# Reordering TensorE's work in a two-layer perceiver kernel: first tile, solve tiles, gate and up products, two weight units

### What is the reference?

```python
s = where(strict, einsum('bihd,bjhd->bhij', k, k) * scale, -inf)   # key scores
p = softmax(s)
beta = hidden_states @ Wb + bb
A = p * beta + eye(T)
u = solve_triangular(A, v, lower=True)                             # T = 32, five doubling steps
sc = where(causal, einsum('bihd,bjhd->bhij', q, k) * scale, -inf)  # query scores
o = einsum('bhij,bhjd->bihd', softmax(sc), u) @ Wo
# feed-forward: weights rounded to fp8
y = ((silu(x @ gate * gate_scale) * (x @ up * up_scale)) @ down) * down_scale
```

### What does the change do?

Six edits. In every solve tile but the last, TensorE does eight instead of four output products between the third and the fourth solve step, and the query scores (`score_qk`) after the fourth step instead of before it; VectorE does its third weight quarter ahead of the causal shift. The beta projection multiplies high and low activations with both weight parts side by side: eight products 32 wide for twelve 16 wide, and one more small addition on VectorE. In the last solve tile the second and third gate/up group go between solve steps 1 and 2 and steps 2 and 3, and the fourth is cut in two halves around the transposition of the output. The first tile's attention goes ahead of the next tile's key and value projections. Units up2 and down0 change places in the order of loading and quantising.

```diff
-("up0", QUANT, (3,)), ("up1", QUANT, (4,)), ("down0", QUANT, (5,)), ("up2", QUANT, (13,)),
+("up0", QUANT, (3,)), ("up1", QUANT, (4,)), ("up2", QUANT, (5,)), ("down0", QUANT, (13,)),
...
+        def gu_bank(n):
+            return {2: B_T, 3: B_V}.get(n, GU_BANKS[n % 4])
...
# VectorE, beta
-                    nc.vector.tensor_tensor(beta[:, g % 2, :], ps[:, B_O, 0:NH], small_bc[:, 0, :],
+                    step(nc.vector.tensor_tensor(beta[:, g % 2, :], ps[:, B_O, 0:NH], small_bc[:, 0, :], ALU.add))
+                    nc.vector.tensor_tensor(beta[:, g % 2, :], beta[:, g % 2, :], ps[:, B_O, NH:2 * NH],
                                             ALU.add).then_inc(beta_ready, 1)
...
# VectorE, a0_slot
                 solve_step(g, 3)
+                if not last_solve(g):
+                    quarter_beside_solve(g, 2)
                 causal_shift(g)
...
-                quarter_beside_solve(g, 2)
                 solve_step(g, 4)
...
# TensorE, beta_project
-                    yield from mm3(ps[:, B_O, 0:NH], lambda k: a_hi[:, g % 2, k, :], lambda k: a_lo[:, g % 2, k, :],
-                                   lambda k: beta_w[:, 0, k, :], lambda k: beta_w[:, 1, k, :], KT, beta_mm)
+                    for k in range(KT):
+                        for part in (a_hi, a_lo):
+                            last = nc.tensor.matmul(ps[:, B_O, 0:2 * NH].rearrange("p (a n) -> p a n", a=2),
+                                                    part[:, g % 2, k, :], beta_w[:, :, k, :],
+                                                    start=(k == 0 and part is a_hi), stop=(k == KT - 1 and part is a_lo))
...
# TensorE, a0_slot
                 if last_solve(g):
                     gate_up(0, 0)
-                    gate_up(0, 1)
...
                 solve_step(g, 0)
                 o_transpose(g - 1)
                 if g > A0[0]:
                     issue(k, 8)
+                if last_solve(g):
+                    gate_up(0, 1)
                 solve_step(g, 1)
                 issue(k)
                 issue(beta_project(g + 1))
                 if last_solve(g):
-                    issue(y, 4)
+                    gate_up(0, 2)
                 solve_step(g, 2)
-                issue(y, 4)
+                issue(y, 5 if last_solve(g) else 8)
+                solve_step(g, 3)
+                issue(y, 2)
                 score_qk(g)
-                solve_step(g, 3)
                 qk_transpose(g + 1)
...
# TensorE, slot
                 o_transpose(g - 1)
+                if g == 0:
+                    attend(g)
                 issue(k_project(g + 1))
...
-                if is_attn(g) and not attends_late(g) and g != 3 * TILES:
+                if is_attn(g) and not attends_late(g) and g not in (0, 3 * TILES):
                     attend(g)
...
# TensorE, behind the last solve tile
             attend(2 * TILES - 1)
-            gate_up(0, 2)
+            gate_up(0, 3, (0,))
             o_transpose(2 * TILES - 1)
-            gate_up(0, 3)
+            gate_up(0, 3, (1,))
             issue(out_project(2 * TILES - 1))
```

More of the change, by code:

```diff
@@ L89 @@
 FP8_MAX = 240.0
-BESIDE_SOLVE = [(name, i) for name in ("gate0", "gate1", "gate2", "up0", "up1", "down0") for i in range(QUARTERS)]
+BESIDE_SOLVE = [(name, i) for name in ("gate0", "gate1", "gate2", "up0", "up1", "up2") for i in range(QUARTERS)]
 BESIDE_SOLVE_FROM, BESIDE_SOLVE_PLACES = TILES, 3
-BESIDE_F0 = [(name, i) for name in ("up2", "down1", "down2") for i in range(QUARTERS)]
+BESIDE_F0 = [(name, i) for name in ("down0", "down1", "down2") for i in range(QUARTERS)]
 BEHIND_SCORES = {"a0k": 1, "a0v": 2, "a0o": 3, "gate0": 4, "gate1": 5, "a1k": 25, "a1v": 26, "a1o": 27, "sign": 28}
-BEHIND_SOLVE = {"gate2": 9, "up0": 10, "up1": 12, "down0": 13, "up2": 14}
+BEHIND_SOLVE = {"gate2": 9, "up0": 10, "up1": 12, "up2": 13, "down0": 14}
 BETA_AT = 0
@@ L350, in slots_free @@
                 eng.wait_ge(y_mm, TILES)
+            elif name == "up2":
+                eng.wait_ge(q_mm, 2 * TILES)
             elif name == "down0":
-                eng.wait_ge(q_mm, 2 * TILES)
+                eng.wait_ge(score_mm, 2 * TILES)
             elif name[:4] == "down" or name == "x1q":
                 eng.wait_ge(v_mm, 2 * TILES)
-            elif name == "up2":
-                eng.wait_ge(score_mm, 2 * TILES)
             elif name == "x1kv":
@@ L732, in _ @@
                             act.wait_ge(fused, n - 1)
-                        nc.scalar.activation(ex[:, m % 2, 0:CHUNK * P], ps[:, GU_BANKS[n % 4], 0:CHUNK * P], ACT.Silu,
+                        nc.scalar.activation(ex[:, m % 2, 0:CHUNK * P], ps[:, gu_bank(n), 0:CHUNK * P], ACT.Silu,
                                              scale=gu_scale[:, 0, m:m + 1]).then_inc(silu_ready, 1)
@@ L1191, in _ @@
                         nc.vector.scalar_tensor_tensor(
-                            out=sc[:, m % 2, 0:CHUNK * P], in0=ps[:, GU_BANKS[n % 4], CHUNK * P:2 * CHUNK * P],
+                            out=sc[:, m % 2, 0:CHUNK * P], in0=ps[:, gu_bank(n), CHUNK * P:2 * CHUNK * P],
                             scalar=gu_scale[:, 1, m:m + 1], in1=ex[:, m % 2, 0:CHUNK * P], op0=ALU.mult,
@@ L1344, in beta_project @@
                     pe.wait_ge(o_ready, a - 1)
-                    yield from mm3(ps[:, B_O, 0:NH], lambda k: a_hi[:, g % 2, k, :], lambda k: a_lo[:, g % 2, k, :],
-                                   lambda k: beta_w[:, 0, k, :], lambda k: beta_w[:, 1, k, :], KT, beta_mm)
+                    for k in range(KT):
[3 more added lines that the diff above has]
+                                                    start=(k == 0 and part is a_hi), stop=(k == KT - 1 and part is a_lo))
+                            if k == KT - 1 and part is a_lo:
+                                last.then_inc(beta_mm, 1)
+                            yield
             def alpha_sums():
@@ L1611, in _, with gate_up @@
             pe.wait_ge(consts_loaded, 16)
-            def gate_up(c, m):
+            def gate_up(c, m, halves=(0, 1)):
                 n = c * MT + m
-                bank = GU_BANKS[n % 4]
+                bank = gu_bank(n)
                 if n == 0:
@@ L1618, in gate_up @@
                 elif n == 2:
+                    pe.wait_ge(o_lo_ready, 2 * TILES - 1)
+                elif n == 3:
                     pe.wait_ge(shifted, 2 * TILES)
-                elif n == 3:
+                elif n == 7:
                     pe.wait_ge(o_ready, 2 * TILES)
                 if n >= 4:
-                    pe.wait_ge(fused, n - 3)
+                    pe.wait_ge(fused, 4 if n == 6 else n - 3)
                 if m == 0:
                     pe.wait_ge(a_ready, 2 * TILES + CHUNK * (c + 1))
-                for half, which in enumerate(("gate", "up")):
+                for half in halves:
+                    which = ("gate", "up")[half]
                     unit = UNIT[which + str(m // 4)]
@@ L1635, in gate_up @@
                                 start=(k == 0 and j == 0), stop=(k == KT - 1 and j == 1))
-                last.then_inc(gu_mm, 1)
+                if half:
+                    last.then_inc(gu_mm, 1)
             def down(c, i, ms):
```

### What did one profiled run look like?

The page is one execution under the profiler, slowest core; times in us unless marked ns, Lnnn a source line. Parts: engine busy times, 40 slices in busy tenths (PEclk is TensorE's granted clock), DMA queues, the critical chain, the costliest instruction groups (busy, mean ns, idle before and its releaser), DMA issues.

```text
span 717.4 us, 34021 instructions
## 1 busy us (share of the span) xinstructions
PE 686.3 (96%) x15588; PEld 576.6 (80%) x15588; DVE 539.1 (75%) x1031; ACT 280.8 (39%) x504; POOL 112.3 (16%) x201
## 2 busy tenths in 40 slices
PE   7899998999999899997999999999999999999997
PEld 6787887787887787785989999997887787888875
DVE  5999866788888776886595454557999876777776
ACT  5534324535535525344393433443543211122112
POOL 3312121120120210200001010111220411232114
PEclk9999999999999999999899999999999999999999
DMA  9432100002200101020130030011330000000001
GB/s 304 125 104 91 62 7 3 7 5 63 63 5 4 46 20 62 5 62 5 60 119 30 1 132 1 5 59 32 102 124 7 3 4 3 3 3 17 16 17 74
DMA packets 16653, 33.31 MB, mean 46 GB/s; under 512 B 2048, under 2 KB 2176, under 8 KB 16512
## 3 DMA queue, kind: packets, MB, share of 16 engines
q1 hardware_dynamic: 15856, 29.95, 12.5%
q0 software_dynamic: 512, 1.05, 0.8%
q10 hardware_dynamic: 144, 0.15, 0.1%
HBM read 29.05 MB, written 2.10 MB: 43 GB/s over the span
## 4 chain that ended last, share of the span: by engine, by line
PE 90%; issue 3%; DVE 3%; ACT 1%; DMA 1%; POOL 1%; SPq 0%; DVEq 0%; ACTq 0%; POOLq 0%
PE ps L1236 15%; PE ps L1238 14%; PE ps L1240 14%; PE ps L1632 12%; PE ps L1383 10%; PE ps L1469 9%; PE ps L1646 6%; PE ps L1270 3%; PE ps L1404 2%; PE ps L1443 2%; PE ps L1371 2%; PE ps L1414 1%; DMA xres<-x 1%; ACT kT_bd L621 0%; DVE stats L837 0%
## 5 line engine op out<-in xcount | busy, mean ns | idle before, releaser
L1236 PE MATMUL ps<-wt,a_hi 128*128 128x512 f32 x252 | 104.1, 413 | 0.7 <-issue 0.7
L1238 PE MATMUL ps<-wt,a_hi 128*128 128x512 f32 x252 | 101.5, 403 | 0.0
L1240 PE MATMUL ps<-wt,a_lo 128*128 128x512 f32 x252 | 100.8, 400 | 0.0
L1469 PEld LDWEIGHTS ps<-solve 32*32 32x32 f32 (+2 forms) x5120 | 65.4, 105 | 24.2 <-issue 21.0
L1469 PE MATMUL ps<-solve 32*32 32x64 f32 (+3 forms) x5120 | 73.3, 207 | 11.3 <-issue 10.0
L1632 PE MATMUL ps<-a_hi,wt 128*128 128x256 f32 x320 | 79.4, 288 | 0.6 <-issue 0.3
L1632 PE MATMUL ps<-a_lo,wt 128*128 128x256 f32 x320 | 79.0, 283 | 0.0
L487 POOL TENSOR_SCALAR norm<-mean_var 128x1 f32<-128x1 f32 x48 | 11.9, 249 | 426.4 <-DVE mean_var L838 426.0
L577 ACT ACTIVATE ex<-sc 128x512 f32<-128x512 f32 x32 | 20.2, 632 | 117.3 <-DVE sc L859 117.2
L1632 PEld LDWEIGHTS ps<-a_hi,wt 128*128 128x128 f32 x320 | 61.2, 191 | 1.1 <-DVE sc L1191 0.5
L1632 PEld LDWEIGHTS ps<-a_lo,wt 128*128 128x128 f32 x320 | 61.6, 192 | 0.2
(11 more groups left out here) (136 smaller groups left out, 1451.3 us busy)
## 6 DMA issues: line engine op xcount, KB each, us to landing
raw<-gate_w SPq DMA_DIRECT2D x3, 1024.0 KB, 5.2
raw<-up_w SPq DMA_DIRECT2D x3, 1024.0 KB, 5.4
raw<-down_w SPq DMA_DIRECT2D x3, 1024.0 KB, 5.5
raw<-a_wqkv SPq DMA_DIRECT2D x3, 1024.0 KB, 5.0
raw<-x_wo SPq DMA_DIRECT2D x2, 1024.0 KB, 6.3
raw<-a_wo SPq DMA_DIRECT2D x2, 1024.0 KB, 5.4
out<-xres SPq DMA_DIRECT2D x8, 256.0 KB, 2.0
xres<-x SPq DMA_DIRECT2D x1, 1280.0 KB, 10.8
```

Of the source, the lines that this page charges most:

```text
L1236: nc.tensor.matmul(dst, hi(k), w_hi_of(k), start=(k == 0), stop=False)
L1238: nc.tensor.matmul(dst, hi(k), w_lo_of(k), start=False, stop=False)
L1240: last = nc.tensor.matmul(dst, lo(k), w_hi_of(k), start=False, stop=(k == nk - 1))
L1469: last = nc.tensor.matmul(solve_out[rows, h, 0:n], LT[used, S * h:S * (h + 1)], LU[used, h, 0:n], start=True, stop=True)
```

### How long did it take before?

| | |
|---|---|
| median of three runs | 722.79 us |
| profiled execution: time / span | 719.57 / 717.4 us |
| TensorE products / weight loads busy | 686.3 us (96%) / 576.6 us (80%) |
| VectorE, ScalarE, GpSimd busy | 539.1, 280.8, 112.3 us |
| TensorE idle, 140 to 320 us (nine stretches of 20 us) | 7.6 us |
| TensorE idle, 320 to 360 us (last solve tile, start of f0) | 5.9 us |
| granted clock, mean; 20 to 40 us; 340 to 360 us | 0.989; 0.91; 0.83 |

### What was expected?

TensorE, busy 96% of the span, was taken as the bound. Savings of 3.6 (beta), 1.5 (third up unit), 2.5 (last tile), about 1 (first tile) and 2.5 us (seven other tiles) made 11 us: 711.5 us, range 704 to 719.

### What happened to the run time?

Slower: a run takes 0.81% more time than it did.

The changed kernel takes 728.04 us (median of seven runs, 723.16 to 731.18) beside 722.34 us for the kernel before on the same chip (718.22 to 726.57): a ratio of 1.0081, 95% interval 1.0046 to 1.0115. It is slower by about 5.8 us. The profiled execution took 730.35 us (span 728.5), where that of before took 719.57 (span 717.4), so the two traces are further apart, 11.1 us, than the medians; single executions scatter by some 8 us. TensorE's granted clock is part of that: its mean was 0.982 in the trace after and 0.989 in the trace before. What is lacking of full speed, the span times one less the mean, comes to 13.1 and 7.9 us, an estimate from these numbers; over all seven executions of the changed kernel the median is 0.987, so much of these 5 us belongs to the one execution that was profiled.

What follows compares the result with a forecast made beforehand.

Steps and rivals of the forecast that it cites:

- First tile: First tile of the first stage: TensorE's gap of 1.97 us was to fall by about 1 us.
- Beta: Beta projection, eight products for twelve: 0.45 us saved in each of eight tiles, 3.6 us in all.
- Eight output products between the solve steps: Seven other solve tiles: output products ahead of the fourth step, scores behind, fill gaps by about a third, 2.5 us.
- The feared delay of the value projection: Seven solve tiles: later query scores delay VectorE's shift and value projection over 1.5 us each; about 725 us.
- Last solve tile and third up unit: Last solve tile: gate and up products fill gaps, 2.5 us net; third up unit ready earlier removes a 1.5 us wait.
- the strongest way to the other side: Solve tiles: later query scores turn 11 us saved into small loss, about 725 us; slower by over 1% had 0.08.

### Why was the prediction wrong?

The forecast was 711.5 us, 11 us saved; the change lost 5.8 us (ratio 1.0081). Main cause: TensorE stands still longer at two places in the first stage, in stops that wait for nothing the trace shows and that lie at fixed counts of instructions. By the ratios to the kernel before, moving the first tile's attention costs about 3.5 us (with it undone the ratio falls from 1.0081 to 1.0032; alone in the old kernel it costs 0.63%, 4.5 us). The shorter beta projection brings a stop of 2.2 to 2.8 us and a spell of low clock at the end of the first stage, 3.4 us (four idle products that restore the places of the instructions behind them: 1.0032 to 0.9985; some of that may be gained elsewhere, as the mean granted clock of all executions rose from 0.986 to 0.991). With both taken away the rest of the change is worth 0.15%, 1 us, which can't be told from nothing.

**First tile: forecast 1 us saved, measured 6.6 us lost in the trace. This step failed.** I read the stop of 1.97 us in the second tile's scores as one that earlier attention would shorten. That stop went, but one of 2.27 us came 127 products ahead of its place, inside the first attention. Counted from a stop of 0.24 us at 17 to 18 us, the stops of 0.9 us or more up to 44 us lie 31 to 32, 159, 286 or 412 products on in the traces of all eight kernels, and the one at the end of the stage lies 2184 products on in each of the three that have it. So the places stay, some 127 products apart in the first stretch, and the order sets what stands there and what waits behind it. In the first tile that is the next tile's key and value products, 4.8 us later than before (25.14 us for 20.30), and with them the value copy on ScalarE, the weight preparation and the first output on VectorE (another 1.60 us of waiting). From 20 to 44 us TensorE is idle 6.7 us for 2.1, and the granted clock fell to its lower level twice, before only once.

Order and load are both needed for the loss. A 1 MB weight load ran up to the stop (416 GB/s from 20 to 21 us, 33 from 22 to 23). With it issued behind the attention and the order kept, the changed kernel took 722.88 us (ratio 1.0022) and the attention ran unbroken; in the kernel before, the attention moved only to behind the key and value products took 721.01 us, where ahead of them it took 725.16. My first explanation, the order alone, fell with the former. How the load makes the stop longer is not shown: the stop of 1.97 us before began at 23.76 us with the DMA engines busy 4% from 22 to 24 us, so it takes no load for a stop.

**Beta: forecast 0.45 us in each of eight tiles; the products did shrink, the time did not.** In the solve tiles eight take 0.89 us where twelve took 1.33. In the seven solve periods (first to last key scores of the solve tiles) the beta products take 3.0 us less, a stop of 0.5 us among them left out, but the periods take 203.42 us for 201.75, and 201.2 to 202.4 us in three other kernels with the new beta (199.2 and 201.3 in two more with the old beta and solve order). Stops rose from 10.0 to 11.3 us, and the mean granted clock of the periods fell from 0.99 to 0.98. I had named the supply of instructions in one tile and then summed TensorE's work as if it alone set the pace in all of them. In the kernel before, 16 KB of instructions came 3.95 us apart on average from 203 to 246.5 us, and adding 280 products by cutting wide ones in two, with no column more, lengthened the seven periods by 6.85 us. So instructions have a price of their own there; that they set the whole pace is likely but not shown, since TensorE's work fills some 95% of the same time.

The Trainium skill, "Runtime: NRT & Kernel Launch", section "Instruction fetch mechanics", says that instructions are refilled in 16 KiB blocks of 256 by the engine's own DMA queue while the current block runs. The trace agrees on the size: stops in the last solve tile before lie about 128 products, each with its weight load, apart, and 123 transfers of the instruction queue moved 2.02 MB. The page calls the cost of a boundary "mostly hidden"; here stops of 1 to 2.8 us were not, and the measurement decides.

**Eight output products between the solve steps: forecast 2.5 us from a third of the gaps; nothing.** The marked stops in the seven periods are 10.0 us before, 11.3 after, and 10.6 to 10.9 in the three other kernels with the new order. Moving wide products within a tile leaves the number of instructions per tile as it was. The feared delay of the value projection by the later query scores did not show either: the stops that wait for another engine are 1.18 us of these in both traces. (I had put such a delay at more than 1.5 us in each of seven tiles and the time then at about 725 us; 1.5 us in each give about 722, and 725 takes 2 us in each.)

**Last solve tile and third up unit: forecast 2.5 and 1.5 us; 1.55 us together in the trace.** The stretch from the last key scores to the first down product is 59.07 us before and 57.52 after, but 57.4 to 59.1 us in four kernels with the old order and 55.5 to 59.4 in four with the new, so no gain is shown. The times given for the gaps there are where TensorE goes on, not where the gaps begin; the distances between them stand. The wait of 1.5 us for the third up unit is gone and a wait of 2.22 us for VectorE's gate/up results stands in its place. VectorE had itself waited 0.96 us for ScalarE, and ScalarE 0.75 us for a layer norm's numbers from GpSimd; what sets the pace there was not tested.

The sign was wrong, and the strongest way to the other side was wrong in kind too: I looked for it in the solve tiles, the loss lay in the stage ahead of them.

### What carries over to other kernels?

When a stop inside a run of small products has no releaser, count the products between stops: if the number is constant, here 126 to 128, the stops belong to the instruction stream. Their places go by the count, whatever the order, and not every place shows a stop each time; so before a reordering ask what will stand at each place and behind it, and what the DMA engines carry then. Removing a few instructions can cost more than it saves by what it shifts behind them; a few idle ones can be tried as a cheap test. Where such a supply is nearly full, price a change by its instructions as well as by its busy time.

### What was not expected of the hardware?

- Four products more made the kernel 3.0 us faster (722.5 to 719.48 us; 3.4 by the ratios): the transfer of the next 16 KB of instructions came at 96 to 98 us instead of 102 to 104, and a stop of 2.79 us was gone.
- A stop in the instruction stream can hang on a bulk load: 2.27 us right behind a load at 416 GB/s, none at that place with the load issued later. Stops come without one too: in the kernel before 1.97 us, with the DMA engines busy 4% from 22 us on to its start (23.76 us).
- Behind stops of 2.27 and 2.79 us the granted clock was 0.50, and wide products then took 0.63 us for 0.40. Behind a wait of 2.22 us at 369 us, among gate and up products, it stayed at 1.00.
